# ScalarE normalises x and VectorE squares h in the first stage; the bias products before the expert loop and the decay selection array go

**Profile.** One profiled execution on the slowest core, in us unless ns is written; L12 is line 12 of the kernel. 1 busy time (PEld: TensorE's weight loads), 2 busy tenths in 40 slices (PEclk: granted clock), 3 DMA queues, 4 the chain that ended last, 5 costly groups with the idle time before them and its releaser, 6 DMA issues.

```text
span 343.9 us, 8068 instructions
## 1 busy us (share of the span) xinstructions
PE 249.2 (72%) x2150; PEld 226.4 (66%) x2151; DVE 258.0 (75%) x1025; ACT 207.9 (60%) x735; POOL 182.1 (53%) x265
## 2 busy tenths in 40 slices
PE   1306267499666336999999998735999998999960
PEld 0105156477545325899888888525999998989960
DVE  6999999458899940158999999988128787878770
ACT  1126677189799963357877776554237776767620
POOL 8936665097487000015688888888103544545451
PEclk9855555589999955699999999955559999999995
DMA  7540000000000330000001721312221333233300
GB/s 199 111 140 0 1 0 2 0 1 3 0 0 2 86 160 2 2 2 0 34 34 66 242 97 66 106 49 91 82 78 41 108 93 99 80 100 85 101 30 0
DMA packets 15861, 20.57 MB, mean 60 GB/s; under 512 B 3264, under 2 KB 13764, under 8 KB 15568
## 3 DMA queue, kind: packets, MB, share of 16 engines
q1 hardware_dynamic: 13040, 13.77, 14.0%
q0 software_dynamic: 2784, 6.37, 5.3%
HBM read 12.56 MB, written 8.01 MB: 60 GB/s over the span
## 4 chain that ended last, share of the span: by engine, by line
DVE 46%; PE 25%; issue 11%; ACT 7%; DMA 4%; DVEq 3%; SPq 1%; POOL 1%; ACTq 0%
DVE h_all L865 7%; PE bank L1481 4%; DVE h_all L1223 4%; DVE work L997 3%; DVE work L1001 3%; DVE h_all L1251 2%; PE bank L1356 2%; PE bank L1321 2%; DVE h_all L1244 2%; DVE ring L1042 2%; DMA x_all<-x 2%; DVEq L1223 2%; PE bank L1440 2%; PE bank L1558 2%; DVE h_all L1233 2%
## 5 line engine op out<-in xcount | busy, mean ns | idle before, releaser
L586 POOL DMA_INDIRECT out<-h_all,vb_all x39 | 38.2, 980 | 55.6 <-DVE h_all L1244 54.1
L1568 PE MATMUL bank<-m_all,h_all 128*128 x312 | 42.0, 278 | 2.6 <-issue 1.8
L1558 PE MATMUL bank<-vb_all,rk_all 128*128 128x128 f32 x312 | 42.9, 283 | 0.2 <-ACT vb_all L809 0.2
L1568 PEld LDWEIGHTS bank<-m_all,h_all 128*128 128x128 f32 x312 | 38.0, 192 | 4.3 <-issue 4.3
L1558 PEld LDWEIGHTS bank<-vb_all,rk_all 128*128 128x128 f32 x312 | 39.5, 199 | 0.6 <-ACT vb_all L809 0.6
L1223 DVE TENSOR_SCALAR h_all<-bank,c 128x128 f32<-128x128 f32 x78 | 23.8, 346 | 18.3 <-PE bank L1558 13.0
L569 POOL DMA_INDIRECT bucket<-work,slot_i x32 | 31.7, 992 | 7.6 <-issue 5.7
L804 ACT ACTIVATE rk_all<-rkT_all,ln_g_sb 128x512 f32 x39 | 28.0, 723 | 8.3 <-issue 8.3
L552 POOL TENSOR_TENSOR ring<-ring,mods 128x256 f32<-128x256 f32 x16 | 11.6, 725 | 39.6 <-DVE ring L1042 39.6
L815 ACT ACTIVATE h_all<-bank,c 128x128 f32<-128x128 f32 x78 | 24.3, 364 | 7.2 <-issue 3.8
L1025 DVE TENSOR_TENSOR ring<-vb_all,bank 128x256 f32<-128x256 f32 x16 | 6.6, 413 | 24.9 <-PE bank L1440 24.6
(11 more groups left out here) (252 smaller groups left out, 893.8 us busy)
## 6 DMA issues: line engine op xcount, KB each, us to landing
vb_all<-bucket SPq DMA_DIRECT2D x39, 130.0 KB, 2.1
x_all<-x SPq DMA_DIRECT2D x8, 256.0 KB, 5.6
rkT_all<-w_t SPq DMA_DIRECT2D x1, 2048.0 KB, 7.7
m_all<-w_t SPq DMA_DIRECT2D x1, 2048.0 KB, 8.6
bucket<-blank SPq DMA_DIRECT2D x1, 1040.0 KB, 5.2
out<-h_all,vb_all POOLq DMA_INDIRECT x39, 2.4
bucket<-work,slot_i POOLq DMA_INDIRECT x32, 2.6
h_all<-b SPq DMA_DIRECT2D x1, 512.0 KB, 3.8
```

The lines of the kernel that those rows point to most:

```text
L586: pool.indirect_dma_start(out=out_rows, out_offset=bass.IndirectOffsetOnAxis(ap=tile_rows[u][:, COL_ID:COL_ID + 1].bitcast(U32), axis=0), ...
L1558: ins = pe.matmul(bank[2 + 2 * half + u % 2][:, at * P:(at + 1) * P], w1_tile[:, u % 4, c * P:(c + 1) * P], zT[u % 2], start=True, stop=True)
L1568: ins = pe.matmul(bank[6 + u % 2][:, 0:D], hidT[u % 2][:, c * P:(c + 1) * P], w2_rows[:, c * D:][:, bass.ds(e, D)], start=(c == 0), stop=( ...
```

**Starting point.**

- time, median of 3: 345.85 us (345.63 to 346.29)
- profiled execution, its own time: 345.66 us
- its span: 343.9 us
- mean granted TensorE clock: 0.818
- busy: PE / DVE / ACT / POOL: 249.2 / 258.0 / 207.9 / 182.1 us
- chain that ended last, by engine: DVE 46%, PE 25%, issue 11%, ACT 7%, DMA 4%
- normalising x, L865 (DVE), 32 instructions: 23.2 us, mean 793 ns
- squares of h, L618 (ACT), 32 activations and 32 reads of the sum: mean 295 ns and 186 ns
- statistics of x, L850 and L853 (DVE), 32 each: mean 275 ns and 153 ns
- selection array, L453, L484, L486 (POOL): 3.5, 7.7, 3.9 us

**Task.**

```python
mod = (_silu(L0_c) @ L0_wmod).reshape(L0_c.shape[0], 6, 1, -1)
sa, ca, ga, sb, cb, gb = (mod[:, 0], mod[:, 1], mod[:, 2], mod[:, 3], mod[:, 4], mod[:, 5])
h = _layernorm(x, axis=-1) * (1 + ca) + sa
x = x + ga * _L0_attn_ref(h, ...)
h = _layernorm(x, axis=-1) * (1 + cb) + sb
x = x + gb * _L0_ffn_ref(h, ...)
# in _L0_attn_ref
decay = -jnp.exp(A_log) * jax.nn.softplus(xf @ W_alpha.T + dt_bias)
rk = rk / jnp.maximum(jnp.linalg.norm(rk, axis=-1, keepdims=True), 1e-12)
dec = jnp.cumsum(decay..., axis=-1)
L_mask = jnp.exp(jnp.where(lower, diff, -jnp.inf))
M = jnp.einsum('bhnid,bhnjd->bhnij', wk_beta, wk) * L_mask
A = solve_triangular(eye + M, jnp.broadcast_to(eye, M.shape), lower=True)
# then a scan over the chunks with the state S; in _L0_ffn_ref
for e in range(nE):
    h = _layernorm(xs, ln_g[e], ln_b[e])
    h = jax.nn.relu(h @ w1[e].T + b1[e])
    ye = xs + h @ w2[e].T + b2[e]
    y = y + jnp.where((es == e)[:, None], ye, 0.0)
```

**Modification.** In the first stage ScalarE normalises x (scale rstd, bias minus mean times rstd, which VectorE makes as nm1), and VectorE gets the sums of squares of h from its mean and variance. The order of both engines' work is new: ScalarE's rk of tiles 8i to 8i+7 comes one step later, and its copy of rkT two steps later. The array that selects decay rows is replaced by a small identity that is broadcast as TensorE's operand. x64_t gets memory of its own and is cleared early. The clearing of the elimination's unknowns moves ahead of the rkT copies. The transposed inverses (y_cmp) are made before the plain ones, and the first join waits for the former only. The products for c1 go; the transposed tile takes scale ln_g and bias ln_b of its expert instead, w1 is copied unscaled, and the hidden bias is b1.

```diff
         x_cmp = sb("x_cmp", [P, NT, Q])
-        sel_x64 = sb("sel_x64", [P, NT * P], BF16)
-        sel = sel_x64[0:3 * Q, :]
-        x64_t = sel_x64[0:64, :].bitcast(F32).rearrange("p (t c) -> p t c", t=NT)
+        x64_sb = sb("x64_sb", [64, NT, 64])
+        x64_t = x64_sb[:]
+        ident3 = sb("ident3", [3 * Q, Q], BF16)
...
-            pool.memset(sel, 0.0).then_inc(s_const, 1)
+            pool.memset(ident3[:], 0.0).then_inc(s_const, 1)
             pool.memset(ones_bf[:], 1.0).then_inc(s_const, 1)
...
-            sel_v = sel.rearrange("k (t q) -> k t q", t=NT)
             for part in range(2):
-                link(pool.affine_select(out=sel_v, in_=sel_v, compare_op=ALU.not_equal, fill=1.0, base=-Q * part,
-                                        pattern=[[-1, NT], [0, P]], channel_multiplier=1))
-            pool.affine_select(out=sel_v, in_=sel_v, compare_op=ALU.not_equal, fill=1.0, base=-2 * Q,
-                               pattern=[[-1, NT], [0, P]], channel_multiplier=1).then_inc(s_const, 1)
+                link(pool.affine_select(out=ident3[:], in_=ident3[:], compare_op=ALU.not_equal, fill=1.0,
+                                        base=-Q * part, pattern=[[-1, Q]], channel_multiplier=1))
+            pool.affine_select(out=ident3[:], in_=ident3[:], compare_op=ALU.not_equal, fill=1.0, base=-2 * Q,
+                               pattern=[[-1, Q]], channel_multiplier=1).then_inc(s_const, 1)
+            pool.memset(x64_t[0:Q, :, Q:64], 0.0).then_inc(s_yzero, 1)
...
             pool.memset(y_all[:], 0.0).then_inc(s_yzero, 1)
             diagonal_blocks(2, range(8, 12))
             diagonal_blocks(3, range(12, LAST_DIAG))
-            pool.wait_ge(s_pc, NCH)
-            pool.memset(x64_t[0:Q, :, Q:64], 0.0).then_inc(s_yzero, 1)
...
-            def squares(i):
+            def normalise(i):
+
+                act.wait_ge(s_nm1, i + 1)
                 for g in (2 * i, 2 * i + 1):
-                    act.wait_ge(s_h, g + 1)
                     for t in range(4 * g, 4 * g + 4):
-
-                        ins = act.activation(rk_all[:, t, :], h_all[:, t, :], ACT.Square, accum_out=ss[:, t:t + 1])
-                ins.then_inc(s_ss, 1)
+                        ins = act.activation(h_all[:, t, :], x_all[:, t, :], ACT.Identity, bias=nm1[:, t:t + 1],
+                                             scale=rstd[:, t:t + 1])
+                    ins.then_inc(s_xn1, 1)
...
                                    rkT_bank(g)[:].rearrange("p (b w) -> p b w", b=B), ACT.Copy).then_inc(s_rkT, 1)
-            rstd1(0)
-            rstd1(1)
             for i in range(4):
-                squares(i)
+                rstd1(i)
+                normalise(i)
                 if i >= 2:
-                    rkT_copy(i - 1)
-                rk_of(i)
-                if i < 2:
-                    rstd1(i + 2)
-                if i == 0:
-                    rkT_copy(i)
+                    rkT_copy(i - 2)
+                if i >= 1:
+                    rk_of(i - 1)
+            rk_of(3)
+            rkT_copy(2)
             act.wait_ge(s_w, 16 * N_SMALL)
             act.activation(neg_a[:], alog[:], ACT.Exp).then_inc(s_nega, 1)
...
-                act.activation(w1_tile[:, u % 4, :], w1_flat[:, bass.ds(e, F)], ACT.Copy,
-                               scale=ln_g_sb[:, bass.ds(e // F, 1)]).then_inc(s_w1t, 1)
-
-            def zT_copy(k, u):
+                act.activation(w1_tile[:, u % 4, :], w1_flat[:, bass.ds(e, F)], ACT.Copy).then_inc(s_w1t, 1)
+
+            def zT_copy(k, u, e):
                 act.wait_ge(s_zTp, k + 1)
-                act.activation(zT[u % 2], bank[u % 2][:, 0:P], ACT.Copy).then_inc(s_zT, 1)
+                act.activation(zT[u % 2], bank[u % 2][:, 0:P], ACT.Identity, bias=ln_b_sb[:, bass.ds(e // F, 1)],
+                               scale=ln_g_sb[:, bass.ds(e // F, 1)]).then_inc(s_zT, 1)
             def hidden(k, u, e):
...
                     ins = act.activation(hidT[u % 2][:, c * P:(c + 1) * P], bank[4 + u % 2][:, (c - FC // 2) * P:][:, 0:P],
-                                         ACT.Relu, bias=c1[:, c:][:, bass.ds(e // P, 1)])
+                                         ACT.Relu, bias=b1_sb[:, c:][:, bass.ds(e // P, 1)])
                 ins.then_inc(s_hT, 1)
             ex = Experts(act, 0)
...
+            def ln1_offset(i):
+                ts = slice(8 * i, 8 * i + 8)
+                dve.wait_ge(s_rstd1, i + 1)
+                dve.scalar_tensor_tensor(nm1[:, ts], mv[:, ts, 0], -1.0, rstd[:, ts], ALU.mult,
+                                         ALU.mult).then_inc(s_nm1, 1)
+
+            def h_squares(i):
+
+                dve.wait_ge(s_h, 2 * i + 2)
+                ts = slice(8 * i, 8 * i + 8)
+                for t in range(8 * i, 8 * i + 8):
+                    ins = dve.bn_stats(st[:, t % 8, :], h_all[:, t, :])
+                link(ins)
+                for t in range(8 * i, 8 * i + 8):
+                    ins = dve.bn_aggr(mv[:, t, :], st[:, t % 8, :])
+                link(ins)
+                link(dve.tensor_tensor(ss[:, ts], mv[:, ts, 0], mv[:, ts, 0], ALU.mult))
+                link(dve.tensor_tensor(ss[:, ts], ss[:, ts], mv[:, ts, 1], ALU.add))
+                dve.tensor_scalar(ss[:, ts], ss[:, ts], float(D), None, ALU.mult).then_inc(s_ss, 1)
+
             def h_of(i):
-                dve.wait_ge(s_rstd1, i + 1)
                 groups = (2 * i, 2 * i + 1)
                 hv = [h_all[:, 4 * g:4 * g + 4, :].rearrange("p (n b) d -> p n b d", b=B) for g in groups]
                 mod = [mods[:, m, :, :].unsqueeze(1).to_broadcast([P, 2, B, D]) for m in range(2)]
-                normed, scaled = [], []
-                for g in groups:
-                    for t in range(4 * g, 4 * g + 4):
-                        ins = dve.tensor_scalar(h_all[:, t, :], x_all[:, t, :], mv[:, t, 0:1], rstd[:, t:t + 1],
-                                                ALU.subtract, ALU.mult)
-                    normed.append(done(ins))
+                scaled = []
                 for j in range(2):
-                    after(normed[j])
+                    dve.wait_ge(s_xn1, groups[j] + 1)
...
             ln1_stats(0)
             ln1_stats(1)
+            ln1_offset(0)
             dve.wait_ge(s_mod, 1)
             for b in range(B):
...
                 dve.tensor_scalar(mods[:, 1, b, :], lo[:, P:2 * P], 1.0, None, ALU.add)
                 ins = dve.tensor_copy(mods[:, 2, b, :], lo[:, 2 * P:3 * P])
             after(done(ins))
+            ln1_offset(1)
             h_of(0)
             bounded(2).then_inc(s_ga, 1)
             ln1_stats(2)
+            h_squares(0)
+            ln1_offset(2)
             h_of(1)
             ln1_stats(3)
+            h_squares(1)
+            ln1_offset(3)
             h_of(2)
+            h_squares(2)
             h_of(3)
+            h_squares(3)
             dve.wait_ge(s_mod, 2)
...
+            dve.wait_ge(s_mod, 2)
+            link(dve.memset(x_blk, 0.0))
+            dve.memset(work[:, 1024:2048][:, 0:1024:Q + 1], 1.0)
...
             dve.wait_ge(s_mdiag, 4 * NQ)
-            dve.transpose(m_blk, y_cmp[:].rearrange("p t j -> p j t"))
-            link(dve.memset(x_blk, 0.0))
-            xb_flat = work[:, 1024:2048]
-
-            dve.memset(xb_flat[:, 0:1024:Q + 1], 1.0).then_inc(s_xinit, 1)
+            dve.transpose(m_blk, y_cmp[:].rearrange("p t j -> p j t")).then_inc(s_xinit, 1)
             dve.wait_ge(s_xinit, 1)
...
             dve.wait_ge(s_xpool, 1)
+            dve.transpose(y_cmp[:].rearrange("p t i -> p i t"), x_blk).then_inc(s_inv, 1)
             dve.transpose(x_cmp[:].rearrange("p t c -> p c t"), x_blk.rearrange("p i c -> p c i")).then_inc(s_inv, 1)
-            dve.transpose(y_cmp[:].rearrange("p t i -> p i t"), x_blk).then_inc(s_inv, 1)
...
-            dve.wait_ge(s_c1p, E)
-            dve.tensor_tensor(c1[:], bank[7][:, 0:E * FC], b1_sb[:], ALU.add).then_inc(s_c1, 1)
-            dve.wait_ge(s_c1, 1)
...
                     ins = dve.tensor_scalar(hidT[u % 2][:, c * P:(c + 1) * P], bank[2 + u % 2][:, c * P:(c + 1) * P],
-                                            c1[:, c:][:, bass.ds(e // P, 1)], 0.0, ALU.add, ALU.max)
+                                            b1_sb[:, c:][:, bass.ds(e // P, 1)], 0.0, ALU.add, ALU.max)
                 ins.then_inc(s_hid, 1)
...
                     dst = bank[4 + q][:, 2 * P * b:2 * P * (b + 1)]
-                    pe.matmul(dst.rearrange("p (h w) -> p h w", h=2), sel[:, t * P:(t + 1) * P],
+                    pe.matmul(dst.rearrange("p (h w) -> p h w", h=2), ident3[:, t:t + 1].to_broadcast([3 * Q, P]),
                               dec_t[:].unsqueeze(1).to_broadcast([3 * Q, 2, P]), start=True, stop=False)
...
-            pe.wait_ge(s_inv, 2)
+            pe.wait_ge(s_inv, 1)
             pe.wait_ge(s_yzero, 2)
...
                 if k >= 1:
+                    pe.wait_ge(s_inv, 2)
...
                 ins.then_inc(s_h2Tp, 1)
-
-            def c1_of(e):
-
```

(23 more changed lines are left out.)

**Estimate beforehand.** The prediction put three places on the chain that sets the end: bias products, clearing and first stage. 345.85 - 4.1 - 1.1 + 1.9 = 342.6 us, range 339.8 to 345.6, with chance 0.82 of faster.

**After the run.**

| | before | after |
|---|---|---|
| median of 5 runs | 346.29 us (345.63 to 347.54) | 348.69 us (348.55 to 350.05) |
| profiled execution, its own time | 345.66 us | 349.54 us |
| its span | 343.9 us | 347.8 us |
| mean granted clock | 0.818 | 0.815 |

The account below looks back on a forecast made before the run.

Parts of the forecast that it names:

- The first stage: Start of kernel: last rk done at 55.3 instead of 57.75 us, but the late rkT copy delays the logits: 1.9 us lost.
- The selection array: Decay-row selection replaced by the small identity: changes no wait that ends last, no term in the sum.
- The expert loop: ScalarE's tile copy gets a bias and a scale: under 0.1 us more, which fits in its waits.
- The bias products ahead of the loop: Behind the scan: without TensorE's 64 products the first tile's transpose starts at about 247.5 us, 4.1 us gained.
- The clock: Expert loop's start: the granted clock rises some 4 us after the dense matmuls begin, equally soon after the earlier start.
- the strongest way to the other side: Loop start: clock rises 18 us after the new start, 2.9 us lost instead of 4.1 gained, 349.5 us; slower given 0.11.
- The clearing ahead of the elimination: Before the elimination: the clearing, 0.92 us and its wait, leaves the chain, 1.1 us gained.
- The order of the two inverses: At the elimination: making the transposed inverses first changes no wait that ends last.

**Why the prediction was wrong.**

The prediction said 342.6 us and a faster kernel; it took 348.69 us, against 346.29 before. The main cause of the measured outcome is the new first stage, in which x is normalised and the gate logits are made (0 to about 63 us before): with the old first stage put back and all else of the change kept, the kernel took 339.3 us, 9.4 us less. It is slow by its order and not by its work: with the same instructions and two of ScalarE's rstd (the scales that normalise x, 0.5 us each) and the last of its copies of the transposed rk (rkT) moved ahead of the rk that stood before them, the kernel took 336.5 us, 12.2 us less. That is also 2.8 us less than with the old stage.

- **The first stage, predicted as 1.9 us lost: the step that failed.** It lost 5.7 us (the last logits ended at 68.6 us instead of 62.9). The mechanism was named rightly: each step's rstd stands behind an rk that waits for VectorE's squares, and the rkT copy of groups 4 and 5 stands behind the last rk. The prediction had the last rk done at 55.3 us; it was done at 59.1. Of the missing 3.8 us, 3.7 are five VectorE steps with both inputs in SBUF, which waited until a multiplication or addition of 128x512 on GpSimd ended. The sum of mean square and variance took 1.13 and 1.12 us instead of 0.17, the squares of the means 0.65 and 0.44 instead of 0.17, and one pair of products for h 2.37 instead of 1.29: 0.96 + 0.95 + 0.48 + 0.27 + 1.08 = 3.74 us. I had priced these steps as if GpSimd were quiet. With GpSimd's multiplications and additions of this stage left out the last logits ended 4.2 us earlier (0.5 of it from an earlier start) and the kernel took 343.9 us, 4.8 less. The Trainium skill, in SBUF — State Buffer, Who interferes with whom, says that a VectorE instruction with two SBUF inputs contends with a GpSimd instruction that reads SBUF, and that whoever comes second waits until the other is done; the trace agrees, with a sum of 8 columns that lasted 1.13 us and ended with GpSimd's multiplication at 48.01 us.
- **The selection array, predicted to change no wait that ends last: wrong.** Its three selects ran on GpSimd until 20.0 us and VectorE's first normalising took 8.42 us beside them, 2.14 us without; the 8.42 us, with the selects beside them, stood in the trace of the kernel before. Dropped alone from the kernel before, the array gave 341.3 us, 5.4 less. The sum needed no term for it, since the new order was stepped through from its own start and the normalising left VectorE at the same time. But the new first stage had to be compared with an old one whose logits end at 57.1 us, not at 62.9, and this made the change look harmless in a stage that it made 11 us longer.
- **The expert loop, predicted to absorb the bias and scale of ScalarE's copy of the transposed tile: wrong.** The copy went from 277 to 459 ns, not by under 0.1 us, and has a register step of 93 ns ahead of it. In a tile at 279 us it starts 0.16 us later after the transpose and takes 0.18 longer, 0.34 us in all, against about 0.26 us that a plain copy has to spare ahead of TensorE's next weight load. That load now starts 0.05 us after the copy's end, and a tile takes 1.97 us instead of 1.90. With a plain copy in its place, without the expert's scale ln_g and bias ln_b, the kernel took 346.5 us, 2.2 less. The Trainium skill, in ScalarE: Activation LUTs, What ACT_TABLE_LOAD costs, gives about 93 ns for each per-partition pointer operand; this trace has 182 ns for the two.
- **The bias products ahead of the loop, predicted 4.1 us gained: 3.7 measured.** From the last sum over experts to the first product with w1 it is 10.8 us instead of 14.5. TensorE had waited for nothing there but its own order; what ends last now are the loads of the first two tiles. To the first tile's transpose, at 252.81, 4.2 us were gained, as predicted; but the second tile's transpose stands ahead of the first product with w1 and waited for its load until 253.84.
- **The clock.** The granted clock was still 0.50 (the lower level, 1.2 GHz) from 256 to 258 us, 0.78 on average from 258 to 262 and 1.00 from 262. Before it was 0.50 until 256 and 0.97 from 256 to 260. By these averages the rise came about 5.7 us after the first product with w1, where it had come 3.9 after it, and not 18: the strongest way to the other side that the prediction named, a clock that needed the bias products to rise, did not happen. The later rise costs under one of the 2.1 us that the loop grew by (an estimate: half of the 1.8 us), the copy most of the rest: with the plain copy, whose clock also rose late (5.2 us after the first product), the stretch from the first product to the end took 91.9 us, against 91.6 before and 93.7 after.
- **The clearing ahead of the elimination, predicted 1.1 us gained: 1.6 measured** from the last decay matrix to the placing of the inverses (29.6 us in each of the six kernels with the clearing moved, 31.2 in the two without). No more was to be had there: ScalarE's scaled copies end at 125.51 us and the placing starts at 125.52, while VectorE's inverses were done at 125.42. The order of the two inverses changed nothing, as predicted: the placing waits for the later one and for ScalarE itself.

In the two profiled executions the steps add up to the miss: 3.8 us more lost in the first stage than predicted, 2.1 in the expert loop and 0.9 at the start of the scan, for which the sum had nothing, and 0.4 less gained ahead of the loop are 7.2 us; the changed kernel ended 3.9 us later where 3.3 us less had been predicted, 7.2 us apart. (The decay matrices' 0.5 us and the clearing's 1.6 together are the 1.1 predicted.) The profiled execution of the changed kernel took 349.54 us, 0.85 above its median, so by the medians the miss is 6.1 us.

By the runs' medians, dropping the array takes the kernel from 346.7 to 341.3 us, the rest outside the first stage to 339.3, and the new first stage to 348.7. The middle step, 2.0 us, is a difference of two runs that were not timed together; no run has these parts alone on the kernel before.

**What to carry to other kernels.**

When work moves between two engines that feed each other in steps, write down the order on both and ask of each small producer (here rstd, 0.5 us) whether it stands behind a consumer that waits for the other engine; here moving two of them cost nothing and gave 8 us (344.5 to 336.5), and 12 us together with one copy. Price every operation with the neighbours that it will run beside, and price each removed part alone on the old kernel too, or a gain of one part covers a loss of another. A copy between two products comes onto the path when more is added to it than it has to spare before its reader (here 0.34 us against 0.26).

**What the runs showed of the hardware.**

- A VectorE sum of 128x8 that takes 166 ns alone took 1.13 us when a GpSimd multiplication of 128x512 had begun just before it, and ended with that multiplication; GpSimd's own multiplication took 1.65 us instead of 1.26 when it began while VectorE's product for h was under way. Eight statistics of 128x128 on VectorE took 1.64 us with and without GpSimd's work beside them.
- GpSimd's three selects on 96x4096 bf16 took 3.9 us each and stretched VectorE's eight normalisings beside them from 2.14 to 8.42 us.
- One ScalarE activation of 128x128 took 277 ns from PSUM with constants, 388 ns from SBUF with a per-partition scale, and with scale and bias 481 ns from SBUF (first stage) or 459 ns from PSUM (expert loop).
